# Later rounding of a layer norm, and an expert feed-forward's products in three rounded terms

### What is the reference?

```python
# sixth: six layers, each attention and then
def ffn_layer(x, g, bln, W1, b1, W2, b2):
    mu = x.mean(-1, keepdims=True)
    var = ((x - mu) ** 2).mean(-1, keepdims=True)
    xn = (x - mu) / jnp.sqrt(var + 1e-05) * g + bln
    hg = xn @ W1 + b1
    a, gate = jnp.split(hg, 2, -1)
    return a * jax.nn.gelu(gate, approximate=False) @ W2 + b2

# eighth, on _layernorm(x): one shared and 8 routed experts, each 256 -> 128 -> 256
shared = jax.nn.silu(X @ sW1 + sb1) @ sW2 + sb2
activation = jnp.sqrt(jax.nn.softplus(jnp.einsum('btd,ed->bte', X, routing_W) + expert_bias))
top_vals, top_idx = jax.lax.top_k(activation, 2)
combine = jnp.sum(jax.nn.one_hot(top_idx, E) * top_vals[..., None], axis=-2)
hdn = jax.nn.silu(jnp.einsum('nd,edh->enh', Xf, rW1) + rb1[:, None, :])
y = jnp.einsum('enh,ehd->end', hdn, rW2) + rb2[:, None, :]
return shared + jnp.einsum('ne,end->nd', cf, y)
```

### Which lines change?

In the transformer, ScalarE's rounding of the norm becomes a step of its own ("xn_high") and stands behind the next projection unit in the list; the table of the exponentials is loaded right behind the last Gelu of a pass. In the experts, up and down products go through `split_matmul`: the up weights, the normed tokens and the hidden tiles are rounded by ScalarE and the rest is taken by VectorE, GpSimd does both for the down weights; the up product of expert n + 2 stands ahead of the down product of expert n, where before it was that of n + 1.

```diff
@@ -967,6 +967,10 @@
         w2 = s.sb("w2", [P, N, D])
+        w1_high, w1_low = s.sb("w1_high", [P, N, KD, HID]), s.sb("w1_low", [P, N, KD, HID], BF16)
+        w2_high, w2_low = s.sb("w2_high", [P, N, D]), s.sb("w2_low", [P, N, D], BF16)
+        xn_high, xn_low = s.sb("xn_high", [P, 2, KD, T]), s.sb("xn_low", [P, 2, KD, T], BF16)
+        h_high, h_low = s.sb("hidden_high", [P, 2, T]), s.sb("hidden_low", [P, 2, T], BF16)
         b1 = s.sb("b1", [P, N])
@@ -995,6 +999,10 @@
         dve_step = s.sig("dve_step", 12)
+        w2_loaded, w1_high_ready, w1_split = s.sig("w2_loaded"), s.sig("w1_high_ready"), s.sig("w1_split")
+        w2_high_ready, w2_split = s.sig("w2_high_ready"), s.sig("w2_split")
+        xn_high_ready, xn_split = s.sig("xn_high_ready"), s.sig("xn_split")
+        h_high_ready, h_split = s.sig("hidden_high_ready", N), s.sig("hidden_split", N)
         block = s.block()
@@ -1003,13 +1011,15 @@
                 extra[4], extra[6] = [("logits", b + 1), ("soft", b + 1)], [("best", b + 1)]
-            order += [("up", b, 0), ("turn", b), ("up", b, 1), ("spread", b, 0)]
+            order += [("up", b, 0), ("turn", b), ("up", b, 1), ("split", b, 0), ("spread", b, 0)]
             for n in range(N):
-                if n + 1 < N and n:
-                    order.append(("up", b, n + 1))
+                if n + 1 < N:
+                    order += [("weigh", b, n + 1), ("split", b, n + 1)]
+                if n + 2 < N:
+                    order.append(("up", b, n + 2))
                 order.append(("down", b, n))
-                if n % 2 == 0 and 0 < n < N - 1:
-                    order.append(("spread", b, n // 2))
+                if n % 2 and n + 1 < E:
+                    order.append(("spread", b, (n + 1) // 2))
                 order += extra[n]
@@ -1027,13 +1037,23 @@
                     .then_inc(loaded.sem, 16)
-            for dst, src in ((w2[:, E, :], a["L3_ffn_sW2"]), (w2[:, 0:E, :], a["L3_ffn_rW2"].rearrange("e p n -> p e n")),
-                             (rb2[0:E, :], a["L3_ffn_rb2"][:, 0:P]), (rb2[TS:TS + E, :], a["L3_ffn_rb2"][:, P:D]),
+            for dst, src in ((w2[:, E, :], a["L3_ffn_sW2"]), (w2[:, 0:E, :], a["L3_ffn_rW2"].rearrange("e p n -> p e n"))):
+                sp.dma_start(dst, src).then_inc(w2_loaded.sem, 16)
+            for dst, src in ((rb2[0:E, :], a["L3_ffn_rb2"][:, 0:P]), (rb2[TS:TS + E, :], a["L3_ffn_rb2"][:, P:D]),
                              (sb2[:, :], a["L3_ffn_sb2"])):
...
             sp.wait_ge(loaded.sem, 16 * 6)
-            sp.wait_ge(down_loaded.sem, 16 * 5)
+            sp.wait_ge(w2_loaded.sem, 16 * 2)
+            sp.wait_ge(down_loaded.sem, 16 * 3)
+
+        @block.gpsimd
+        def _(pool):
+            full, high, low = (v[:, :, :].rearrange("p e n -> p (e n)") for v in (w2, w2_high, w2_low))
+            pool.wait_ge(w2_loaded.sem, 16 * 2)
+            pool.tensor_tensor(high.bitcast(F32R), full, K.one[:, 0:1].broadcast_to([P, N * D]), ALU.mult).then_inc(w2_high_ready.sem, 1)
+            pool.wait_ge(w2_high_ready.sem, 1)
+            pool.tensor_tensor(low, full, high, ALU.subtract).then_inc(w2_split.sem, 1)
 
@@ -1056,17 +1076,22 @@
                 e = (n + E) % N
-                if n == 0 and b == 0:
-                    pe.wait_ge(loaded.sem, 16 * 6)
+                if n == 0:
+                    if b == 0:
+                        pe.wait_ge(w1_split.sem, 1)
+                    pe.wait_ge(xn_split.sem, xn_split.at(b, 1))
                 if n >= 2:
...
                 for k in range(KD):
-                    ins = pe.matmul(ps[:, UP_BANKS[n % 2], :], w1[:, e, k, :], normed[b % 2][:, k, :], start=k == 0, stop=k == KD - 1)
+                    ins = split_matmul(pe, ps[:, UP_BANKS[n % 2], :], (w1_high[:, e, k, :], w1_low[:, e, k, :]),
+                                       (xn_high[:, b % 2, k, :], xn_low[:, b % 2, k, :]), start=k == 0, stop=k == KD - 1)
                 ins.then_inc(u_ready.sem, 1)
...
                 if i == 0:
+                    if b == 0:
+                        pe.wait_ge(loaded.sem, 16 * 6)
                     pe.wait_ge(cfT_ready.sem, cfT_ready.at(b, 1))
@@ -1078,17 +1103,16 @@
                 if n == 0:
-                    pe.wait_ge(hs_ready.sem, hs_ready.at(b, 1))
                     if b == 0:
-                        pe.wait_ge(down_loaded.sem, 16 * 5)
+                        pe.wait_ge(down_loaded.sem, 16 * 3)
+                        pe.wait_ge(w2_split.sem, 1)
                     else:
                         pe.wait_ge(x_done.sem, b)
-                    src = hs[:, b * N % 3, :]
-                else:
-                    pe.wait_ge(hc_ready.sem, hc_ready.at(b, n))
-                    src = hc[:, n % 2, :]
+                pe.wait_ge(h_split.sem, h_split.at(b, n + 1))
                 for m in range(KD):
-                    ins = pe.matmul(ps[:, Y_BANKS[m], :], w2[:, e, m * P:(m + 1) * P], src, start=n == 0, stop=False)
+                    columns = slice(m * P, (m + 1) * P)
+                    ins = split_matmul(pe, ps[:, Y_BANKS[m], :], (w2_high[:, e, columns], w2_low[:, e, columns]),
+                                       (h_high[:, n % 2, :], h_low[:, n % 2, :]), start=n == 0, stop=False)
                 ins.then_inc(down_done.sem, 1)
@@ -1171,10 +1195,13 @@
                 dve.wait_ge(h_ready.sem, h_ready.at(b, (n + 1) // 2))
-                if n >= 3:
-                    dve.wait_ge(down_done.sem, down_done.at(b, n - 1))
                 dve.tensor_tensor(hc[:, n % 2, :], hs[:, (b * N + n) % 3, :], ps[:, SPREAD_BANKS[(n + 1) % 2], :], ALU.mult)\
                     .then_inc(hc_ready.sem, 1)
+
+            def split(b, n):
+                src = hc[:, n % 2, :] if n else hs[:, b * N % 3, :]
+                dve.wait_ge(h_high_ready.sem, h_high_ready.at(b, n + 1))
+                dve.tensor_tensor(h_low[:, n % 2, :], src, h_high[:, n % 2, :], ALU.subtract).then_inc(h_split.sem, 1)
 
@@ -1182,12 +1209,20 @@
                     ln.dve_scale(dve, b)
+                    if b == 0:
+                        dve.wait_ge(w1_high_ready.sem, 1)
+                        dve.tensor_tensor(w1_low[:, :, :, :], w1[:, :, :, :], w1_high[:, :, :, :], ALU.subtract).then_inc(w1_split.sem, 1)
+                    dve.wait_ge(xn_high_ready.sem, xn_high_ready.at(b, 1))
+                    dve.tensor_tensor(xn_low[:, b % 2, :, :], ln.xn[:, :, :], xn_high[:, b % 2, :, :], ALU.subtract)\
+                        .then_inc(xn_split.sem, 1)
                 elif what == "soft":
...
                     best(b)
-                elif what == "up" and at[0]:
+                elif what == "weigh":
                     weighted(b, *at)
+                elif what == "split":
+                    split(b, *at)
                 elif what == "update":
@@ -1207,6 +1242,22 @@
                     logs = True
+                    if b == 0:
+                        act.wait_ge(loaded.sem, 16 * 6)
+                        act.activation(w1_high[:, :, :, :].bitcast(F32R), w1[:, :, :, :], ACT.Copy).then_inc(w1_high_ready.sem, 1)
+                elif what == "scale":
+                    act.wait_ge(ln.xn_ready.sem, ln.xn_ready.at(b, 1))
+                    act.activation(xn_high[:, b % 2, :, :].bitcast(F32R), ln.xn[:, :, :], ACT.Copy).then_inc(xn_high_ready.sem, 1)
+                elif what == "split":
+                    n = at[0]
+                    if n:
+                        act.wait_ge(hc_ready.sem, hc_ready.at(b, n))
+                    else:
+                        act.wait_ge(hs_ready.sem, hs_ready.at(b, 1))
+                    if n >= 2 or b:
+                        act.wait_ge(down_done.sem, down_done.at(b, n - 1))
+                    src = hc[:, n % 2, :] if n else hs[:, b * N % 3, :]
+                    act.activation(h_high[:, n % 2, :].bitcast(F32R), src, ACT.Copy).then_inc(h_high_ready.sem, 1)
                 elif what == "soft":
@@ -1228,7 +1279,7 @@
                     if n == 3:
-                        act.wait_ge(down_done.sem, down_done.at(b, 1))
+                        act.wait_ge(h_split.sem, h_split.at(b, 1))
                     if n >= 4:
@@ -1348,11 +1399,12 @@
             if not qkv:
-                order = ["mean", "var", ("xn", 0), ("xn", 1), ("xn_low", 0), ("xn_low", 1), ("up", 0)]
+                order = ["mean", "var", ("xn", 0), ("xn", 1), ("xn_high", 0), ("xn_high", 1), ("xn_low", 0), ("xn_low", 1), ("up", 0)]
                 for f in range(1, NF):
...
                 return order + [("down", NF - 1)]
-            between = {(0, 2): ["mean"], (0, 4): ["var"], (0, 5): [("xn", 0)], (1, 0): [("xn", 1)], (1, 1): [("xn_low", 0)], (1, 2): [("xn_low", 1)], (1, 4): [("up", 0)],
+            between = {(0, 2): ["mean"], (0, 4): ["var"], (0, 5): [("xn", 0)], (1, 0): [("xn_high", 0), ("xn", 1)], (1, 1): [("xn_high", 1), ("xn_low", 0)],
+                       (1, 2): [("xn_low", 1)], (1, 4): [("up", 0)],
```

(6 more changed lines are left out.)

### What does the profiler show before the change?

One profiled execution on the slowest core, in us unless ns is written; L12 is line 12 of the kernel. 1 busy time (PEld: TensorE's weight loads), 2 busy tenths in 40 slices (PEclk: granted clock), 3 DMA queues, 4 the chain that ended last, 5 costly groups with the idle time before them and its releaser, 6 DMA issues. The chain is left out here.

```text
span 4270.9 us, 69854 instructions
## 1 busy us (share of the span) xinstructions
PE 3926.1 (92%) x27388; PEld 2099.6 (49%) x27388; DVE 2666.7 (62%) x4492; ACT 2083.6 (49%) x5405; POOL 1267.8 (30%) x1054
## 2 busy tenths in 40 slices
PE   8988889897999999999999999999999999997988
PEld 3543444353555555554555555555555555553543
DVE  2334458526776776777776776777776776674432
ACT  2222222225556656665556656665556556661232
POOL 0012000004422652355522652355432552330000
PEclk9999999898999999999999999999999999998899
DMA  2000000003000210011000210011000210010000
GB/s 64 1 23 1 13 20 1 20 1 98 23 16 16 61 33 14 19 51 43 25 16 19 58 33 14 18 53 42 24 17 17 58 33 14 19 38 13 0 23 20
DMA packets 70825, 114.53 MB, mean 27 GB/s; under 512 B 21676, under 2 KB 41320, under 8 KB 70248
## 3 DMA queue, kind: packets, MB, share of 16 engines
q1 hardware_dynamic: 70504, 110.11, 9.3%
HBM read 61.85 MB, written 4.19 MB: 15 GB/s over the span
## 5 line engine op out<-in xcount | busy, mean ns | idle before, releaser
L1879 POOL TENSOR_TENSOR l2f_by_token<-l2f_by_token,l2f_sin_part 128x512 f32<-128x512 f32 x384 | 509.7, 1328 | 1702.9 <-DVE l2f_sin_part L1701 1702.9
L41 PE MATMUL l2f_ps<-l2f_wqkv,l2f_xs 128*128 128x512 f32 x1152 | 688.3, 597 | 88.6 <-DVE l2f_sin_part L1701 83.1
L1957 ACT ACTIVATE l2f_by_token<-l2f_ps,l2f_neg_max 128x128 f32<-128x128 f32 x1536 | 548.9, 419 | 33.6 <-DVE l2f_neg_max L1709 33.4
L42 PE MATMUL l2f_ps<-l2f_wqkv_low,l2f_xs 128*128 128x512 bf16 x1152 | 459.6, 399 | 0.0
L43 PE MATMUL l2f_ps<-l2f_wqkv,l2f_xs_low 128*128 128x512 bf16 x1152 | 457.7, 397 | 0.0
L1885 POOL TENSOR_TENSOR l2f_by_token<-l2f_by_token,l2f_rnorm 128x512 f32<-128x512 f32 x384 | 388.4, 1043 | 193.5 <-ACT l2f_rnorm L1935 193.5
L1697 DVE TENSOR_TENSOR l2f_by_token<-l2f_ps,l2f_rotary 128x512 f32<-128x512 f32 x384 | 263.4, 686 | 256.1 <-ACT l2f_qk_squares L1924 252.1
L1924 ACT ACTIVATE l2f_qk_squares<-l2f_ps 128x512 f32<-128x512 f32 x384 | 224.4, 591 | 376.5 <-PE l2f_ps L43 376.5
L1957 ACT ACTIVATION_READ_ACCUMULATOR l2f_by_token<-l2f_ps,l2f_neg_max 128x1 f32 x1536 | 382.0, 258 | 0.0
L1559 PE MATMUL l2f_ps<-l2f_qT,l2f_wo 128*128 128x512 f32 x768 | 378.4, 615 | 0.0
L42 PE MATMUL l2f_ps<-l2f_lows,l2f_w 128*128 128x512 bf16 (+2 forms) x864 | 341.6, 395 | 0.0
(11 more groups left out here) (439 smaller groups left out, 7351.8 us busy)
## 6 DMA issues: line engine op xcount, KB each, us to landing
l2f_v_by_window<-l2f_v_by_window SPq DMA_DIRECT2D x168, 256.0 KB, 3.1
l2f_by_token<-in_L_ffn_Wqkv SPq DMA_DIRECT2D x72, 256.0 KB, 2.9
l2f_by_token<-in_L_ffn_W SPq DMA_DIRECT2D x36, 256.0 KB, 2.9
l2f_wo<-in_L_ffn_Wo SPq DMA_DIRECT2D x6, 1024.0 KB, 5.6
l2f_rotary<-in_rotary SPq DMA_DIRECT2D x6, 512.0 KB, 3.7
x<-in_xT SPq DMA_DIRECT2D x2, 1024.0 KB, 6.5
l0f_w<-in_L_ffn_W SPq DMA_DIRECT2D x2, 1024.0 KB, 5.9
l1f_weights<-in_L_ffn_w SPq DMA_DIRECT2D x2, 1024.0 KB, 6.1
```

The source lines that it names most:

```text
L41: pe.matmul(out, weights[0].bitcast(F32R), moving[0].bitcast(F32R), start=start, stop=False)
L42: pe.matmul(out, upper(weights[0]), moving[1], start=False, stop=False)
L1879: pool.tensor_tensor(part, part, tsn[:, n % 2, :], ALU.add).then_inc(rope_ready.sem, 1)
L1957: ins = act.activation(prob[:, p % 2, (a2 * NT + t) * P:(a2 * NT + t + 1) * P], ps[:, h % 4, t * P:(t + 1) * P], ACT.Exp, bias=negmax[:, h ...
```

### How fast was the old version?

| | |
|---|---|
| time before, median of 3 | 4269.78 us (4269.35 to 4282.9) |
| the profiled execution's own time | 4272.7 us |
| its span | 4270.9 us |
| mean granted TensorE clock | 0.968 of full speed |
| TensorE matmul busy | 3926.1 us (92%) |
| TensorE weight load busy | 2099.6 us (49%) |
| VectorE busy | 2666.7 us (62%) |
| ScalarE busy | 2083.6 us (49%) |
| GpSimd busy | 1267.8 us (30%) |
| first and last start of a product of the experts | 4070.5 us, 4258.7 us |

### What did the forecast say?

The prediction took TensorE to limit the transformer's stretch and summed 4270 - 41 (transformer) - 7 (experts) = 4222 us, range 4190 to 4252 us.

### Did it help?

Change in run time: -0.78%.

The changed kernel takes 4240.56 us (median of 4 runs, 4234.72 to 4244.29) against 4270.89 us before (4 runs, 4269.35 to 4282.9): ratio 0.9922, 95% interval 0.9899 to 0.9944. The profiled execution has a span of 4236.1 us. It is 34.8 us shorter than the span of before, and the two stages move in opposite directions.

What follows compares the result with a forecast made beforehand.

Steps and rivals of the forecast that it cites:

- the bank comes free 1.8 us earlier per pass: Transformer, first projection products: rounding behind the next square frees the bank earlier; 23 overlapping passes give -41 us.
- TensorE limits the stretch: Transformer: TensorE limits the stretch around the first projection, so it keeps the 1.8 us per pass.
- The earlier load of the exponentials' table: Transformer, ahead of the turned copies: the table load should fit into idle time; no cost was counted.
- 72 pairs of the experts' products: Experts: two products in three rounded terms take 1.40 us instead of 1.72 in fp32; 72 pairs give -23 us.
- About 5 us at the start: Experts, ahead of the first routing: dividing up weights holds VectorE some 3 us, with the norm's low part about 5.
- 3 us of idle time in three batches: Last expert, behind the next batch's routing: two more steps per hidden tile leave TensorE idle perhaps 3 us more.
- 1.5 us at the end: End of the experts: two more steps before the down product leave TensorE idle 1.5 us more.
- Sum: Whole kernel: transformer -41 us and experts net about -7 us take 4270 to 4222 us.
- The rival: VectorE's work paces the transformer, table load delays copies 1.28 us a pass, TensorE awaits splits: about 4295 us; slower: 0.04.

### Why the prediction had the direction right and the size of its terms wrong

The main cause of the measured outcome is the order of ScalarE's work in the transformer: with the rounding's new place alone the transformer took 2728.1 us against 2786.4, all of what the full change gave there, and the whole kernel had a ratio of 0.9864 to the kernel before. The experts gave 20 us of it back: with their change alone their stage (from the cross attention's last value product to the end) took 229.7 us against 210.1. In that stage TensorE stood idle 53.2 us instead of 23.8, and 71.8 us instead of 28.2 were at half clock (1.2 GHz).

- *VectorE and ScalarE wait for each other at the norm, and the bank comes free 1.8 us earlier per pass, which TensorE keeps: -41 us.* The mechanism was right, and so was the size where the clock does not come in: passes without a stretch at half clock went from 118.7 to 116.9 us. But the stage gained 58.2 us (54.6 against a second profile with the old order). Missing was the clock: before, TensorE waited 2.60 us for a bank once in each of 23 passes, and in 19 of them about 3.4 us at 1.2 GHz followed, worth another 0.8 us each (119.5 against 118.7 us); after the change no such stretch is left. The Trainium skill, "TensorE: Matmul & The Clock Gate", section "HAM oscillation — how this bites in real kernels", describes a kernel whose waits between groups of products bring the clock down at every group, and counts half of the time at the low clock as lost. The trace agrees in kind: the time at half clock in the transformer fell from 71.7 to 6.8 us. By that page's count the 64.9 us that went would be worth 32 us (an estimate from that page); the stage gained 17 us beyond the 41, so here the measurement is lower.
- *TensorE limits the stretch, so it keeps the whole gain.* Only in part: of TensorE's waits for a free bank 52.8 us went, and 23.0 came back as waits for the norm's low part (1.9 to 24.9 us), so VectorE still paces the step behind.
- *The earlier load of the exponentials' table, ahead of ScalarE's copies of the turned queries and keys, fits into idle time.* It did: with and without it the transformer took 2728.2 and 2728.1 us.
- *72 pairs of the experts' products, in three rounded terms instead of full fp32, give -23 us.* The rate was right (1.37 us for a pair against 1.72). It could be kept only where TensorE did not wait: with the routing's choice moved behind the last expert's division, the time from one batch's update of x to the next fell to 36.4 us on average, against 42.4 before and 43.3 with the change as it was.
- *About 5 us at the start for dividing the up weights and the norm.* This is the step that failed first: by the first update of x, the stage was 16.4 us late, and the routing weights had come 11.3 us late. The prediction put GpSimd's division of the down weights, on an engine idle in this stage before, at nothing. Its two instructions of 4.63 and 5.92 us held up two of VectorE's, 5.05 us instead of 1.22 and 4.83 instead of 0.19. With the down weights divided by ScalarE and VectorE behind the routing instead, the stage was 8.1 us shorter and the routing weights came only 4.4 us later than before: what the 5 us did price was sized well. Most of the rest of the 16.4 us is the first of the waits in the next point, which stands ahead of that update: with it removed the update came 5.9 us earlier. The Trainium skill, "SBUF — State Buffer", section "SBUF: two separate sides", has VectorE and GpSimd share one pair of ports as an exclusive lock: between a GpSimd instruction and a VectorE one with two inputs in SBUF (the on-chip memory that holds the tensors), the one that starts first holds it for its whole length, and the other is blocked. The trace agrees: both stretched instructions have two SBUF inputs, and the one between them with a single SBUF input kept its 0.18 us.
- *3 us of idle time in three batches, at the last expert, behind the next batch's routing, and 1.5 us at the end.* The wait was found in the right place and came to 4.85 us against 0.8, so 4 us more; the end took 0.7 us more. Missed was what follows a wait: nine microseconds at half clock each time. With the choice of the next batch's experts moved behind the last expert's division, the stage was 26.6 us shorter, where the idle time alone is 13.5 (three times 4.85 less 0.34).
- *Sum.* The experts were forecast at -7 us and came to +19.7, the transformer at -41 and came to -58.2. The two misses have opposite signs, so the total of 4222 us was only 19 us too low: that it came so near is luck. The range of 4190 to 4252 us was wide enough for either miss by itself (4205 and 4249 us), so that it held says little of the terms. The rival (nothing gained in the transformer, and TensorE waits for the divisions: 4295 us) had its second half right: the kernel with the experts' change alone took 4290.5 us.

### What carries over to other kernels?

In a queue that works in order, look at what stands behind a wait: an operation that waits for another engine, placed ahead of one which that engine needs next, costs both. Price TensorE's idle time with what the clock does behind it, from a stretch of the same trace. And before giving set-up work to an idle GpSimd, look at what VectorE does in the same microseconds: here 10.6 us of free work cost 8 us on the critical path.

### What did the runs show of the hardware?

- In each of 23 passes TensorE waited 0.75 us, worked 2.1 us and waited 2.60 us; some 3.4 us at 1.2 GHz followed in 19 of them and none in the other four. The waits of 1.03 and 1.08 us that replaced them were followed by none in all 23. A wait of 4.85 us was followed by about 9 us at that level.
- VectorE's 128x32 instruction of 0.19 us took 4.83 us and its 128x1024 one 5.05 us instead of 1.22 beside GpSimd's 128x2304 ones. Both went back to 0.19 and 1.22 us with GpSimd silent. The 2.56 us VectorE instruction just ahead of them overlapped GpSimd by less than a microsecond and was not longer than one that ran without it (2.55 us).
- The stretch from the transformer's last score to the last value product of the cross attention, with the same instructions in all kernels, had between 54.6 and 119.3 us at half clock in seven profiles and took 221.0 to 252.9 us: 64.7 us more at half clock, 31.9 us longer. In the transformer a stretch of 3.4 us at half clock cost 0.8 us. Stage lengths from the trace therefore separated kernels that their total times, 10 to 20 us apart, hardly did.
